# Four-layer graph network on one core: zeroing the adjacency on four queues, and the first layer's input made tile by tile inside the building of the adjacency

## The chip, the cores and the metric

The kernel runs on one core of one Trainium2 chip. The metric is device microseconds of one execution. An engine is named as in the profile: PE is TensorE (PEld its weight loads), DVE is VectorE, ACT is ScalarE, POOL is GpSimd, SP is SyncE, which here only issues DMAs.

## The reference, cut to what matters

Four layers run over 3125 nodes with 128 features and 50000 edges that are sorted by destination. Each layer normalises x, applies a ReLU, and adds its result to x. Only the start matters here:

```python
edge_index = jnp.stack([src, dst])
h = jnp.maximum(_layernorm(x, axis=-1), 0.0)
x = x + _L0_gnn_ref(h, edge_index, ...)      # agg = segment_sum(h[src], dst), then an MLP on h + agg
...
h = jnp.maximum(_layernorm(x, axis=-1), 0.0)
x = x + _L1_gnn_ref(h, edge_index, ...)      # three graph convolutions with the same edges
```

All four layers sum over the same edges. The kernel therefore builds one dense adjacency (how many edges go from node s to node d) and uses it as a matrix.

## The kernel before, in words

**The adjacency.** `A` is an SBUF tensor of 25 tiles, each of 128 partitions x 3200 float16 (6400 bytes a partition). A tile is zeroed in one instruction through a float32 view of 1600 elements (`zeros_of(lo, hi)`). The tiles are numbered 0 to 24. Tiles 22 to 24 first hold scratch arrays of the edge preparation (`PREP_TILES`), so they can be zeroed only when the keys have been transposed out of them (semaphore `s_keyT`).

**The start on each engine, before the change.** SP issues the loads of dst and src (L404, L405), of x into `G` (L408, L411), and of `eps` (L412). POOL makes iotas and an identity, zeroes tiles 13 to 21 in one memset (L535), then waits for `eps` and works out `one_eps` (L538), then waits for the variances and raises them to the power -0.5 (L546: `rstd`, 25 values a partition). DVE zeroes tiles 0 and 1 (L1076), waits for the edges, and prepares keys from them in a chain of small instructions (L1079 to L1099). PE transposes the keys (L745 to L747). DVE meanwhile takes the statistics of x (L1110 to L1117), copies the transposed keys out of PSUM (L1119 to L1132), waits for `rstd`, and makes `shift` (L1134). ACT zeroes tiles 2 to 12 (L587), waits for `s_keyT`, zeroes tiles 22 to 24 (L591), waits for `shift`, and makes the first layer's input: 25 ReLUs over `G`, one a tile (L597).

**Building the adjacency.** The edges form 400 chunks of 125. For each chunk DVE makes two one-hot matrices: `hot_places` (L1143, a tensor_tensor of two SBUF inputs, one for four chunks) and `hot_keys` (L1148, a tensor_scalar, one for each chunk). PE multiplies them (L757) into PSUM. The chunks form 276 units (`UNITS`): 24 of four chunks, 52 of two, 200 of one. For each unit ACT copies the product out of PSUM to float16 `counts` (L605) and DVE adds it to a window of `A` (L1175). DVE makes the hots `AHEAD` = 6 chunks ahead of the chunk whose unit it adds. There are 5 buffers of `counts`, 8 PSUM banks, and 12 buffers of hots. Before the first hot DVE waits for all zeroes (`s_zero`) in the kernel before. PE, ACT and DVE are each a queue in program order: what stands behind a waiting instruction waits with it.

**What comes after.** The sums over `A` (L801, PE) and the four layers; none of that is touched.

Of the kernel before, what the change touches and what calls it, by code (L numbers as in the profile page):

```python
# [8 lines left out]
ALU = mybir.AluOpType  # L9
ACT = mybir.ActivationFunctionType  # L10
# [3 lines left out]
P = 128  # L14
D = 128
N = 3125
TILES = -(-N // P)
NPAD = TILES * P
# [22 lines left out]
WIDE_HOTS = 8  # L41
PREP_TILES = 3
DVE_ZEROS = 2
ACT_ZEROS = 11

PREPARED = 18
WIDE_STEPS = 4
# [6 lines left out]
BLOCKS = 5  # L54
BT = TILES // BLOCKS
# [48 lines left out]
def build(nc, t, ctx):  # L104
    def sem(name):
        return ctx.enter_context(nc.semaphore(name))
# [3 lines left out]
    A = ctx.enter_context(nc.sbuf_tensor("adjacency", [P, TILES, NPAD], FP16))  # L110
# [38 lines left out]
    mean_var = take(TILES * 2)[:, :].rearrange("p (t s) -> p t s", t=TILES)  # L149
    rstd = take(TILES + 1)[:, 0:TILES]  # L150
    shift = take(TILES + 1)[:, 0:TILES]
# [19 lines left out]
    G = G_flat.rearrange("p (t f) -> p t f", t=TILES)  # L171
# [92 lines left out]
    s_iota16 = sem("iota16_made")  # L264
    s_ident = sem("ident_made")
    s_zero = sem("a_zeroed")
    s_prep = sem("dve_prep")
    s_keyT = sem("keys_transposed")
    s_keysb = sem("keys_in_sbuf")
# [19 lines left out]
    s_rs = sem("rstd_ready")  # L289
    s_sh = sem("shift_ready")  # L290
    s_h = sem("h_block_ready")
# [96 lines left out]
        return parts_of(p)[:, ds(c, 1), k, :, :].rearrange("p a t f -> p (a t f)")  # L388

    W = NPAD + P  # L390

    def diagonal(a, b):

# [9 lines left out]
    def _(sp):  # L403
# [5 lines left out]

        sp.wait_ge(s_misc, 1)  # L410
        sp.dma_start(G[0:LAST, TILES - 1, :], t["x"][(TILES - 1) * P:N, :]).then_inc(s_x, 16)  # L411
        sp.dma_start(one_eps, t["L0_gnn_eps"].partition_broadcast(P).rearrange("p a b -> p (a b)")).then_inc(s_eps, 16)  # L412

        sp.wait_ge(s_acc, BUILT)
# [50 lines left out]
        for l in range(2):  # L465
# [10 lines left out]
            with sp.Fori(0, SLICES // 2) as i:  # L476
                c = i * 2
# [36 lines left out]
        sp.wait_ge(s_fin[0], 16 * 4)  # L514
        sp.wait_ge(s_fin[1], 16 * 2)

    def zeros_of(lo, hi):

        return A32[:, lo * NPAD // 2:hi * NPAD // 2]

    @block.gpsimd
    def _(pool):
        pool.memset(G[:, TILES - 1, :], 0.0).then_inc(s_misc, 1)
        pool.iota(iota_i, [[1, KEYS]], base=0, channel_multiplier=0).then_inc(s_iota, 1)
        pool.iota(iota_each_i.rearrange("p (n c) -> p n c", c=GROUP), [[1, P], [0, GROUP]], base=0,
                  channel_multiplier=0).then_inc(s_iota, 1)
        pool.memset(ident, 0.0).then_inc(s_ident, 1)
        pool.wait_ge(s_ident, 1)
        pool.affine_select(out=ident, in_=ident, compare_op=ALU.not_equal, fill=1.0, base=0,
# [2 lines left out]
        pool.memset(ones16, 1.0).then_inc(s_ones16, 1)  # L532
        pool.wait_ge(s_ident, 2)
        pool.tensor_copy(ident16, ident).then_inc(s_ident, 1)
        pool.memset(zeros_of(DVE_ZEROS + ACT_ZEROS, TILES - PREP_TILES), 0.0).then_inc(s_zero, 1)  # L535
        pool.wait_ge(s_ident, 4)
        pool.wait_ge(s_eps, 16)
        pool.tensor_scalar(one_eps, one_eps, 1.0, 1.0 / LN_SCALE, ALU.add, ALU.mult).then_inc(s_misc, 1)  # L538
# [44 lines left out]
    def _(act):  # L583
        act.preload_act_table(ACT.Copy)
        act.wait_ge(s_ones, 2)
        for tt in range(DVE_ZEROS, DVE_ZEROS + ACT_ZEROS):
            last = act.activation(zeros_of(tt, tt + 1), zero.broadcast_to([P, NPAD // 2]), ACT.Copy)  # L587
# [3 lines left out]
            last = act.activation(zeros_of(tt, tt + 1), zero.broadcast_to([P, NPAD // 2]), ACT.Copy)  # L591
        last.then_inc(s_zero, 1)

        act.wait_ge(s_sh, BLOCKS)
        for c in range(BLOCKS):
            for tt in range(c * BT, (c + 1) * BT):
                last = act.activation(G[:, tt, :], G[:, tt, :], ACT.Relu,  # L597
                                      bias=shift[:, tt:tt + 1], scale=rstd[:, tt:tt + 1])
            last.then_inc(s_h, 1)

        for u, (k, m) in enumerate(UNITS):
            act.wait_ge(s_out, k + m)
            if u >= COUNTS:
                act.wait_ge(s_acc, u - COUNTS + 1)
            act.activation(counts[:, u % COUNTS, :], psum[:, u % BANKS, 0:KEYS], ACT.Copy).then_inc(s_cnt, 1)  # L605

        def flat(v):
            return v.rearrange("p t f -> p (t f)")
# [414 lines left out]
    def _(dve):  # L1023
# [49 lines left out]
            dve.sem_inc(s_ad[g], 16)  # L1073
        dve.memset(ones, 1.0).then_inc(s_ones, 1)
        dve.memset(zero, 0.0).then_inc(s_ones, 1)
        dve.memset(zeros_of(0, DVE_ZEROS), 0.0).then_inc(s_zero, 1)  # L1076
        dve.wait_ge(s_edges, 32)

        link(dve.tensor_copy(dst_f, dst_i))  # L1079
# [45 lines left out]
        for m in (4, 2, 1):  # L1125
# [4 lines left out]
            link(dve.tensor_scalar(base_odd[:, here], bases[:, :, 1], float(PAIR), None, ALU.mult))  # L1130
            dve.tensor_tensor(base_pair[:, here], bases[:, :, 0], base_odd[:, here], ALU.add).then_inc(s_base, 1)
        dve.tensor_scalar(wide, widest, float(WIN), None, ALU.is_ge).then_inc(s_keysb, 1)  # L1132
        dve.wait_ge(s_rs, BLOCKS)
        dve.scalar_tensor_tensor(out=shift, in0=mean_var[:, :, 0], scalar=-1.0, in1=rstd, op0=ALU.mult,  # L1134
                                 op1=ALU.mult).then_inc(s_sh, BLOCKS)
        dve.wait_ge(s_keysb, 7)
        dve.wait_ge(s_base, 3)
        dve.wait_ge(s_iota16, 2)
        dve.wait_ge(s_zero, 3)

        def hot_places(b, chunk):

# [7 lines left out]
        def hot(k):  # L1150

            b = k % HOTS
            if k % GROUP == 0 and k >= HOTS:

                dve.wait_ge(s_out, k + GROUP - HOTS)
            elif k >= HOTS:
                dve.wait_ge(s_out, k + 1 - HOTS)
            if k % GROUP == 0:
                hot_places(b, k)
            hot_keys(b, k).then_inc(s_hk, 1)  # L1160
# [9 lines left out]
        def add(u, lo):  # L1170
            dve.wait_ge(s_cnt, u + 1)
            if u:
                dve.wait_ge(s_acc, u)
            win = A[:, :, ds(lo, WIN)]
            dve.tensor_tensor(win, win, counts[:, u % COUNTS, :].rearrange("p (t w) -> p t w", w=WIN),  # L1175
                              ALU.add).then_inc(s_acc, 1)

        for k in range(AHEAD):
            hot(k)
        for k in range(CHUNKS):  # L1180
            u = UNIT_OF[k]
            first, m = UNITS[u]
            if k == first and u % LOADED == 0:
                lows = first_destinations(u)
            if k + AHEAD < CHUNKS:
                hot(k + AHEAD)
            if k == first + m - 1:
                add(u, lows[u % LOADED])
        dve.wait_ge(s_acc, BUILT - 1)
        dve.wait_ge(s_hk, CHUNKS)  # L1190

# [399 lines left out]
```

## Time and profile before

| | |
|---|---|
| median of 3 runs | 1521.45 us (1520.79 to 1523.45) |
| profiled execution, its own time | 1519.52 us |
| its span in the profile | 1517.4 us |
| busy over the span | PE 87%, DVE 67%, ACT 35%, POOL 5% |
| granted TensorE clock, mean | 0.90 |

The span runs from the first instruction to the last; the execution's own time is 2.1 us longer. The shares are averages over stages with different limits: the change lies in the first stage (the preparation) and in the stage behind it (the building of the adjacency), so those stages are read by themselves. A row of the timeline gives the start, the duration, the engine, the line and the shapes of one instruction or of a run of equal ones, and in brackets how long the engine had been idle before and what released it. An engine that waits for a lock, and not for a semaphore, shows as busy: its instruction is then long.

### The profile page before, as it was taken

How to read it: one execution, taken by the hardware profiler on the slowest of the kernel's cores; microseconds unless marked ns; L12 is line 12 of the kernel's file. 1: busy time of each engine (PE TensorE's matmuls, PEld its weight loads, DVE VectorE, ACT ScalarE, POOL GpSimd, SP SyncE). 2: the span in 40 equal slices, each digit the busy share in tenths (PEclk: the TensorE clock that was granted, in tenths of full speed). 3: DMA queues.
4: the chain of work that ended last, by engine and by line, in shares of the span. 5: the costliest groups of instructions: out<-in, count | busy, mean ns of one | idle time of the engine just before them, and what ended most of it. 6: DMA issues, size and time to landing. Idle time of an engine off the chain costs nothing.

```text
span 1517.4 us, 21936 instructions
## 1 busy us (share of the span) xinstructions
PE 1312.7 (87%) x6094; PEld 755.0 (50%) x6094; DVE 1009.6 (67%) x3288; ACT 536.0 (35%) x990; POOL 74.7 (5%) x66
## 2 busy tenths in 40 slices
PE   1677777779886999999599999998999999949998
PEld 1221111146663677777355555554555555437775
DVE  8899888845554433334488878885888888763333
ACT  6445776632222310100343334452334443331000
POOL 5000000001112000000200000000000000030000
PEclk9987555579998999999699999999999999969999
DMA  2000000043343000010713333341233332590011
GB/s 53 1 0 1 0 1 0 1 140 126 125 156 114 1 0 1 0 44 0 143 39 71 80 81 68 68 103 34 65 72 68 71 79 61 220 339 0 0 35 34
DMA packets 196327, 94.64 MB, mean 62 GB/s; under 512 B 165047, under 2 KB 189854, under 8 KB 196254
## 3 DMA queue, kind: packets, MB, share of 16 engines
q1 hardware_dynamic: 196254, 93.82, 22.4%
q8 instruction: 27, 0.44, 0.1%
q14 instruction: 46, 0.38, 0.1%
HBM read 27.49 MB, written 25.36 MB: 35 GB/s over the span
## 4 chain that ended last, share of the span: by engine, by line
PE 70%; DVE 18%; issue 5%; DVEq 3%; ACT 3%; POOL 1%; DMA 0%; SPq 0%; ACTq 0%; POOLq 0%
PE psum L801 26%; PE psum L963 18%; PE psum L953 18%; DVE adjacency L1175 7%; DVE arena L1148 4%; PE psum L886 2%; DVEq L1175 2%; PE psum L819 1%; DVEq L1164 1%; PE psum L831 1%; PE psum L934 1%; PE psum L825 1%; DVE arena L1273 1%; DVE arena L1271 1%; ACT arena L656 1%
## 5 line engine op out<-in xcount | busy, mean ns | idle before, releaser
L801 PE MATMUL psum<-adjacency,arena 128*128 (+1 forms) x3000 | 433.1, 302 | 38.0 <-issue 15.5
L801 PEld LDWEIGHTS psum<-adjacency,arena 128*128 128x128 f16 x3000 | 292.2, 99 | 168.8 <-issue 52.3
L953 PE MATMUL psum<-arena 128*128 (+1 forms) x800 | 319.6, 501 | 1.6 <-ACT arena L709 1.6
L963 PE MATMUL psum<-adjacency,arena 128*128 128x400 f32 x800 | 315.4, 503 | 3.4 <-DVE adjacency L1473 3.4
L757 PE MATMUL psum<-arena 125*128 125x500 f16 x400 | 193.7, 539 | 85.0 <-DVE arena L1148 77.7
L1473 DVE CUSTOM_DVE_ANT_0 adjacency<-adjacency 128x400 f32<-128x400 f32 x400 | 224.9, 571 | 16.8 <-ACT adjacency L724 6.9
L1466 DVE CUSTOM_DVE_ANT_0 adjacency<-adjacency,psum 128x400 f32<-128x400 f16 x400 | 225.2, 565 | 7.5 <-PE psum L953 5.0
L724 ACT ACTIVATE adjacency<-adjacency,arena 128x400 f32<-128x400 f32 x400 | 209.5, 615 | 46.4 <-DVE arena L1490 46.4
L963 PEld LDWEIGHTS psum<-adjacency,arena 128*128 128x128 f32 x800 | 152.1, 191 | 123.0 <-issue 6.3
L953 PEld LDWEIGHTS psum<-arena 128*128 128x128 f32 x800 | 147.6, 189 | 111.3 <-issue 3.6
L605 ACT ACTIVATE arena<-psum 128x500 f16<-128x500 f32 x276 | 161.6, 587 | 100.6 <-PE psum L757 50.7
L757 PEld LDWEIGHTS psum<-arena 125*128 125x128 f16 x400 | 45.3, 113 | 233.2 <-DVE arena L1148 209.4
L1148 DVE TENSOR_SCALAR arena<-arena 125x500 f16<-125x500 f16 x400 | 129.4, 347 | 23.2 <-issue 22.3
L1175 DVE TENSOR_TENSOR adjacency<-adjacency,arena 128x500 f16 x276 | 115.4, 418 | 9.6 <-ACT arena L605 6.7
L726 ACT ACTIVATE adjacency<-psum 128x400 f32 x16 | 8.0, 503 | 261.1 <-PE psum L963 261.1
L640 ACT ACTIVATE arena<-arena 128x640 f16<-128x640 f32 x15 | 12.4, 828 | 190.2 <-DVE arena L1389 190.2
L656 ACT ACTIVATE arena<-psum,arena 128x128 f32<-128x128 f32 x100 | 37.6, 457 | 100.9 <-PE psum L825 100.9
L1375 DVE TENSOR_TENSOR arena<-psum,arena 128x640 f32<-128x640 f32 x20 | 16.5, 825 | 83.5 <-PE psum L886 83.5
L1365 DVE TENSOR_SCALAR arena<-psum 128x320 f32<-128x320 f32 x40 | 19.7, 492 | 75.6 <-PE psum L801 74.1
L1453 DVE TENSOR_SCALAR adjacency<-adjacency 128x2000 f16<-128x2000 f16 x80 | 54.1, 676 | 0.0
L1143 DVE TENSOR_TENSOR arena<-arena 125x512 f16<-125x512 f16 x100 | 42.1, 421 | 0.0
L1271 DVE TENSOR_TENSOR arena<-psum,arena 128x512 f32<-128x512 f32 x25 | 17.3, 692 | 35.7 <-PE psum L819 33.0
(167 smaller groups left out, 815.9 us busy)
## 6 DMA issues: line engine op xcount, KB each, us to landing
adjacency_by_src<-adjacency SPq DMA_DIRECT2D x5, 4000.0 KB, 12.8
adjacency<-adjacency_by_src SPq DMA_DIRECT2D x2, 8000.0 KB, 22.4
x_after_l<-arena SPq DMA_DIRECT2D x10, 320.0 KB, 4.9
arena<-x_after_l SPq DMA_DIRECT2D x10, 320.0 KB, 3.6
arena<-in_x SPq DMA_DIRECT2D x8, 320.0 KB
adjacency<-adjacency_by_src SPq DMA_DIRECT2D x1, 2400.0 KB, 10.8
adjacency<-adjacency_by_src SPq DMA_TRANSPOSE x80, 4.3
out<-arena SPq DMA_DIRECT2D x4, 320.0 KB, 2.6
```

What stands on the lines that cost most here:

```text
L605: act.activation(counts[:, u % COUNTS, :], psum[:, u % BANKS, 0:KEYS], ACT.Copy).then_inc(s_cnt, 1)
L656: last = act.activation(gel[:, k, :], psum[:, 6, k * P:(k + 1) * P], ACT.Gelu, bias=beta[:, k:k + 1], scale=gamma[:, k:k + 1])
L724: act.activation(Z[b][:, j, :], Z[b][:, j, :], ACT.Exp, bias=neg_top[:, ds(c, 1)]).then_inc(s_e, 1)
L757: pe.matmul(psum[:, u % BANKS, 0:KEYS], hot_slo[:, k % HOTS // GROUP, :, k % GROUP], hot_key[:, k % HOTS, :], start=(k == first), stop=(k ...
L801: last = pe.matmul(psum[:, bank, 0:HALF], parts_of(p)[:, tt // BT, k, tt % BT, :], A[:, tt, ds(c * BW + h * HALF, HALF)], start=start, sto ...
L953: pe.matmul(psum[:, j % SBANKS, 0:SW], HT[:, j * P:(j + 1) * P], HT[:, ds(c * SW, SW)], start=True, stop=True).then_inc(s_s, 1)
L963: pe.matmul(psum[:, 5 + b, 0:SW], H[:, j, :], Z[b][:, j, :], start=(j == 0), stop=(j == TILES - 1))\
L1148: return dve.tensor_scalar(hot_key[:, b, :], iota16[0:EC, :], keyT[:, ds(chunk, 1)], None, ALU.is_equal)
L1175: dve.tensor_tensor(win, win, counts[:, u % COUNTS, :].rearrange("p (t w) -> p t w", w=WIN), ALU.add).then_inc(s_acc, 1)
L1453: dve.tensor_scalar(mask[:, SBANKS * h:SBANKS * (h + 1), :], Ab[b][:, j:j + SBANKS, :], 1.0, None, ALU.min).then_inc(s_mask, 1)
L1466: dve.tensor_tensor_reduce(Z[b][:, j, :], mask[:, j % (2 * SBANKS), :], psum[:, j % SBANKS, 0:SW], 1.0, 0.0, ALU.mult, ALU.max, rowmax[:, ...
L1473: dve.tensor_tensor_reduce(Z[b][:, j, :], Z[b][:, j, :], Ab[b][:, j, :], 1.0, 0.0, ALU.mult, ALU.add, rowsum[:, b, j:j + 1]).then_inc(s_p, 1)
```

## The change

Zeroing is divided anew. DVE keeps tiles 0 and 1, ACT takes tiles 2 to 14 and, after the transposes, 22 to 24 as before. POOL zeroes tiles 15 and 16, and does so ahead of the identity. A new DMA on SP's queue copies tile 0, once it is zero, into tiles 17 to 21. DVE's wait for the zeroes moves from ahead of the first hot to behind the first six chunks' hots, and now has three semaphores. The 25 ReLUs leave their place ahead of the units: tile t is made right behind the count of unit t + 8. DVE's `shift` moves from ahead of the hots to behind the addition of unit 4, and takes its wait for POOL's `rstd` along.

```diff
-ACT_ZEROS = 11
+POOL_ZEROS = 2
+DMA_ZEROS = 5
+ACT_ZEROS = 13
+H_FIRST = 8
+SHIFT_AT = 4
...
 (SP)
         sp.dma_start(G[0:LAST, TILES - 1, :], t["x"][(TILES - 1) * P:N, :]).then_inc(s_x, 16)
+        sp.wait_ge(s_zsrc, 1)
+        sp.dma_start(A[:, ZEROS_AT:ZEROS_AT + DMA_ZEROS, :],
+                     A[:, 0:1, :].broadcast_to([P, DMA_ZEROS, NPAD])).then_inc(s_zdma, 16)
         sp.dma_start(one_eps, t["L0_gnn_eps"]...).then_inc(s_eps, 16)
...
 (POOL)
+        pool.memset(zeros_of(POOL_AT, POOL_AT + POOL_ZEROS), 0.0).then_inc(s_zero, 1)
         pool.memset(ident, 0.0).then_inc(s_ident, 1)
...
-        pool.memset(zeros_of(DVE_ZEROS + ACT_ZEROS, TILES - PREP_TILES), 0.0).then_inc(s_zero, 1)
         pool.wait_ge(s_ident, 4)
         pool.wait_ge(s_eps, 16)
...
 (ACT)
-        act.wait_ge(s_sh, BLOCKS)
-        for c in range(BLOCKS):
-            for tt in range(c * BT, (c + 1) * BT):
-                last = act.activation(G[:, tt, :], G[:, tt, :], ACT.Relu,
-                                      bias=shift[:, tt:tt + 1], scale=rstd[:, tt:tt + 1])
-            last.then_inc(s_h, 1)
         for u, (k, m) in enumerate(UNITS):
             ...
             act.activation(counts[:, u % COUNTS, :], psum[:, u % BANKS, 0:KEYS], ACT.Copy).then_inc(s_cnt, 1)
+            tt = u - H_FIRST
+            if tt == 0:
+                act.wait_ge(s_sh, BLOCKS)
+            if 0 <= tt < TILES:
+                done = act.activation(G[:, tt, :], G[:, tt, :], ACT.Relu, bias=shift[:, tt:tt + 1],
+                                      scale=rstd[:, tt:tt + 1])
...
 (DVE)
-        dve.wait_ge(s_rs, BLOCKS)
-        dve.scalar_tensor_tensor(out=shift, ...).then_inc(s_sh, BLOCKS)
...
-        dve.wait_ge(s_zero, 3)
...
         for k in range(AHEAD):
             hot(k)
+        dve.wait_ge(s_zsrc, 1)
+        dve.wait_ge(s_zero, 2)
+        dve.wait_ge(s_zdma, 16)
         for k in range(CHUNKS):
             ...
             if k == first + m - 1:
                 add(u, lows[u % LOADED])
+                if u == SHIFT_AT:
+                    dve.wait_ge(s_rs, BLOCKS)
+                    dve.scalar_tensor_tensor(out=shift, ...).then_inc(s_sh, BLOCKS)
```

On DVE, at the start of the building of the adjacency, this stands before the change. L1132 is the last instruction of the key preparation, L1134 makes `shift`, L1143 and L1148 make the hots, L1164 loads the destinations of the first units into registers, L1175 is the first addition.

```order
L1132 TENSOR_SCALAR arena<-arena 1x1
L1134 SCALAR_TENSOR_TENSOR arena<-arena 128x25 [waits rstd_ready]
L1143 TENSOR_TENSOR arena<-arena 125x512 [waits iota16_made,a_zeroed,bases_in_sbuf,keys_in_sbuf]
L1148 TENSOR_SCALAR arena<-arena 125x500 x4
L1143 TENSOR_TENSOR arena<-arena 125x512
L1148 TENSOR_SCALAR arena<-arena 125x500 x2
L1164 TENSOR_LOAD arena
L1148 TENSOR_SCALAR arena<-arena 125x500 x2
L1143 TENSOR_TENSOR arena<-arena 125x512
L1148 TENSOR_SCALAR arena<-arena 125x500 x2
...
L1175 TENSOR_TENSOR adjacency<-adjacency,arena 128x25x20
```

The same place on DVE after the change, with that kernel's line numbers (L1146 is the end of the key preparation, L1153 and L1158 make the hots, L1185 is the addition, L1204 makes `shift`):

```order
L1146 TENSOR_SCALAR arena<-arena 1x1
L1153 TENSOR_TENSOR arena<-arena 125x512 [waits iota16_made,bases_in_sbuf,keys_in_sbuf]
L1158 TENSOR_SCALAR arena<-arena 125x500 x4
L1153 TENSOR_TENSOR arena<-arena 125x512
L1158 TENSOR_SCALAR arena<-arena 125x500 x2
L1174 TENSOR_LOAD arena [waits zeros_copied,a_zeroed,first_tiles_zeroed]
L1158 TENSOR_SCALAR arena<-arena 125x500 x2
L1153 TENSOR_TENSOR arena<-arena 125x512
L1158 TENSOR_SCALAR arena<-arena 125x500 x2
...
L1185 TENSOR_TENSOR adjacency<-adjacency,arena 128x25x20
L1204 SCALAR_TENSOR_TENSOR arena<-arena 128x25 [waits rstd_ready]
```

The wait for `rstd` is gone from ahead of the hots and stands behind the fifth addition (the rows of the first four are left out); the wait for the zeroes stands behind six chunks' hots; four more hots lie between it and the first addition, as they lay between the register load and the first addition before.

On SP, at the start of the program, this stands before the change (L411 loads the last, short tile of x; L412 loads `eps`):

```order
L408 DMA arena<-in_x 128x5x128 x4
L408 DMA arena<-in_x 128x4x128
L411 DMA arena<-in_x 53x128 [waits small_constants_ready]
L412 DMA arena<-in_L_gnn_eps 128x1
L415 DMA arena<-in_L_gnn_W 128x512 [waits chunk_added]
```

After the change, L420 is the copy of zeroes and L422 loads `eps`:

```order
L415 DMA arena<-in_x 128x5x128 x4
L415 DMA arena<-in_x 128x4x128
L418 DMA arena<-in_x 53x128 [waits small_constants_ready]
L420 DMA adjacency<-adjacency 128x5x3200 [waits first_tiles_zeroed]
L422 DMA arena<-in_L_gnn_eps 128x1
L425 DMA arena<-in_L_gnn_W 128x512 [waits chunk_added]
```

The copy of zeroes stands behind the loads of x and ahead of the load of `eps`, for which POOL waits before it makes `rstd`.

## Rows read from the trace of the kernel before

**Rows 1.** Chain that ended last, 0 to 50 us, in order: start us, us, what

```profile
6.11 10.27 DVE adjacency L1079
...
31.44 4.35 POOL arena L546
...
36.10 9.73 ACT arena L597 x25
```

**Rows 2.** Timeline, first 25 us, POOL and DVE

```profile
3.04 0.20 POOL L527 MEMSET arena<- 128x128 f32 x1
...
3.38 2.73 DVE L1076 MEMSET adjacency<- 128x3200 f32 x1 [0.62 <-issue]
...
3.76 0.29 POOL L534 CAST arena<-arena 128x128 f16<-128x128 f32 x1
3.99 12.10 POOL L535 MEMSET adjacency<- 128x14400 f32 x1
...
6.02 10.34 DVE L1079 CAST adjacency<-adjacency 100x500 f32<-100x500 int32 x1
...
20.34 0.42 DVE L1093 CAST adjacency<-adjacency 100x500 f32<-100x500 int32 x1
```

**Rows 3.** Timeline of DVE, 31 to 47 us

```profile
31.11 0.18 DVE L1117 TENSOR_SCALAR arena<-arena 128x25 f32<-128x25 f32 x1
...
34.44 0.13 DVE L1132 TENSOR_SCALAR arena<-arena 1x1 int32<-1x1 f32 x1
35.88 0.18 DVE L1134 SCALAR_TENSOR_TENSOR arena<-arena 128x25 f32<-128x25 f32 x1 [1.31 <-POOL arena L546]
36.09 0.42 DVE L1143 TENSOR_TENSOR arena<-arena 125x512 f16<-125x512 f16 x1
...
39.80 0.60 DVE L1148 TENSOR_SCALAR arena<-arena 125x500 f16<-125x500 f16 x2
46.53 0.42 DVE L1175 TENSOR_TENSOR adjacency<-adjacency,arena 128x500 f16 x1 [6.13 <-ACT arena L605]
```

**Rows 4.** Timeline, 1326 to 1361 us: DVE beside POOL's additions to the adjacency

```profile
1326.64 2.60 POOL L579 TENSOR_TENSOR adjacency<-adjacency,arena 128x1280 f16<-128x1280 f16 x1 [577.25 <-DMA adjacency<-adjacency_by_src]
...
1327.33 1.93 DVE L1540 TENSOR_SCALAR arena<-arena 128x8 f32<-128x8 f32 x1
...
1359.79 1.12 POOL L579 TENSOR_TENSOR adjacency<-adjacency,arena 128x384 f16<-128x384 f16 x1 [1.94 <-DMA adjacency<-adjacency_by_src]
1360.06 0.87 DVE L1063 TENSOR_TENSOR arena<-arena 128x5 f32<-128x5 f32 x1
```

**Rows 5.** Windows: us, busy time of each engine, PEclk, DMA share, GB/s

```profile
9.00:10.00 1.00, 0.00 (x0) 0.00 (x0) 1.00 (x1) 1.00 (x2) 1.00 (x1) 1.00 0.40 80
...
318.00:326.00 8.00, 8.00 (x61) 5.76 (x60) 0.00 (x1) 2.02 (x2) 0.00 (x0) 1.00 1.02 413
1308.00:1324.00 16.00, 16.00 (x45) 8.93 (x44) 11.78 (x48) 10.91 (x22) 0.00 (x0) 0.91 1.02 422
```

**Rows 6.** DMA issues, whole span: KB each where known, median us from issue to landing

```profile
adjacency<-adjacency_by_src SPq DMA_TRANSPOSE x80, 4.3
...
arena<-in_L_gnn_b SPq DMA_DIRECT2D x2, 0.5 KB, 2.1
...
arena<-in_L_gnn_eps SPq DMA_DIRECT2D x1, 0.5 KB, 5.2
```

**Rows 7.** Timeline of ACT, first 33 us

```profile
2.81 15.79 ACT L587 ACTIVATE adjacency<-arena 128x1600 f32<-128x1600 f32 x11 [0.80 <-DVE arena L1075]
28.23 4.38 ACT L591 ACTIVATE adjacency<-arena 128x1600 f32<-128x1600 f32 x3 [9.63 <-PE psum L747]
```

**Rows 8.** Groups by line, 46.5 to 87 us: busy us, mean ns | idle before us

```profile
L605 ACT ACTIVATE arena<-psum 128x500 f16<-128x500 f32 x25 | 14.7, 587 | 26.2 <-PE psum L757 26.0
```

**Rows 9.** Groups by line, 87 to 99 us: busy us, mean ns | idle before us

```profile
L605 ACT ACTIVATE arena<-psum 128x500 f16<-128x500 f32 x13 | 7.6, 587 | 5.3 <-PE psum L757 5.2
...
L1175 DVE TENSOR_TENSOR adjacency<-adjacency,arena 128x500 f16 x13 | 5.3, 409 | 0.0
```

More of the change, by code:

```diff
@@ L266, in build @@
     s_zero = sem("a_zeroed")
+    s_zsrc = sem("first_tiles_zeroed")
+    s_zdma = sem("zeros_copied")
     s_prep = sem("dve_prep")
@@ L390, in build @@
     W = NPAD + P
+    ZEROS_AT = DVE_ZEROS + ACT_ZEROS + POOL_ZEROS
     def diagonal(a, b):
@@ L515, in _ @@
         sp.wait_ge(s_fin[1], 16 * 2)
+    POOL_AT = DVE_ZEROS + ACT_ZEROS
+    assert ZEROS_AT + DMA_ZEROS == TILES - PREP_TILES
     def zeros_of(lo, hi):
@@ L605, in _ @@
             act.activation(counts[:, u % COUNTS, :], psum[:, u % BANKS, 0:KEYS], ACT.Copy).then_inc(s_cnt, 1)
+            tt = u - H_FIRST
[4 more added lines that the diff above has]
+                                      scale=rstd[:, tt:tt + 1])
+                if tt % BT == BT - 1:
+                    done.then_inc(s_h, 1)
         def flat(v):
@@ L1075, in _ @@
         dve.memset(zero, 0.0).then_inc(s_ones, 1)
-        dve.memset(zeros_of(0, DVE_ZEROS), 0.0).then_inc(s_zero, 1)
+        dve.memset(zeros_of(0, DVE_ZEROS), 0.0).then_inc(s_zsrc, 1)
         dve.wait_ge(s_edges, 32)
@@ L1132, in _ @@
         dve.tensor_scalar(wide, widest, float(WIN), None, ALU.is_ge).then_inc(s_keysb, 1)
-        dve.wait_ge(s_rs, BLOCKS)
-        dve.scalar_tensor_tensor(out=shift, in0=mean_var[:, :, 0], scalar=-1.0, in1=rstd, op0=ALU.mult,
-                                 op1=ALU.mult).then_inc(s_sh, BLOCKS)
         dve.wait_ge(s_keysb, 7)
@@ L1188, in _ @@
                 add(u, lows[u % LOADED])
+                if u == SHIFT_AT:
+                    dve.wait_ge(s_rs, BLOCKS)
+                    dve.scalar_tensor_tensor(out=shift, in0=mean_var[:, :, 0], scalar=-1.0, in1=rstd, op0=ALU.mult,
+                                             op1=ALU.mult).then_inc(s_sh, BLOCKS)
         dve.wait_ge(s_acc, BUILT - 1)
```

## The prediction

> **What bounds the kernel now.** The chain that ended last comes first, because only what stands in it costs time. In its first 50 us three pieces are long: a DVE cast of 10.27 us, a POOL instruction of 4.35 us and 25 ACT ReLUs of 9.73 us [rows 1]. The first addition to the adjacency, L1175, begins at 46.53 us [rows 3]. From there DVE is the bound of the building: from 87 to 99 us its additions wait for nothing, while ACT idles 5.3 us of the 12 [rows 9]. The PE-bound layers behind it are untouched. So the question is how much earlier the first addition begins, and whether the building still runs at DVE's pace.
>
> The timeline then says why each piece is long. The cast L1079 lasts 10.34 us. An equal cast, L1093 (same shape, same types), lasts 0.42 [rows 2]. It is not waiting for data: the DMA stream has all but ended at 10 us (80 GB/s from 9 to 10, [rows 5]), yet the cast ends at 16.36, just behind POOL's memset of nine tiles, which ends at 3.99 + 12.10 = 16.09 [rows 2]. The same is seen twice elsewhere: a DVE tensor_scalar of 8 elements takes 1.93 us and ends at 1329.26, POOL's L579 beside it ends at 1329.24; a two-input tensor_tensor of 5 elements takes 0.87 and ends at 1360.93, POOL's at 1360.91 [rows 4]. So some DVE instructions, with one or two inputs in SBUF, stand until POOL's instruction is over. DVE's memset L1076 (2.73 us for 3200 elements) is not one of them: the memset of 128 elements on POOL takes 0.20, POOL's 14400 take 12.10, which is 0.83 ns an element throughout [rows 2], and DVE's costs as much an element beside POOL's work.
>
> **The change part by part.** All times are of the profiled execution.
>
> *The cast.* POOL now zeroes 3200 elements a partition: 0.20 + 3072 x 0.83 ns = 2.8 us, from 3.1 us (where L527 stood) to 5.9. Its small instructions move behind it; they took from 3.04 to 4.05 [rows 2], so they end near 6.9. DVE's memset ends at 6.11 as before, since POOL's memsets don't slow it. The cast follows: at 6.5 if it slips in at once, at 7.3 if POOL's last small ones hold it. I take **6.9 instead of 16.36: 9.5 us earlier** (9.1 to 9.9). The chain behind it holds no other wait that could take this up: the statistics need x, and the stream of x ended near 10 us while they start 7.9 us behind the cast, near 15; the transposes need POOL's identity, ready near 7. From the end of the cast to the end of L1132 it is 34.57 - 16.36 = 18.2 us [rows 2, 3], so L1132 ends at 25.1.
>
> *The wait for `rstd`.* Before, DVE idles 1.31 us for POOL's L546 and then makes `shift`; the first hot begins at 36.09, 1.5 us behind the end of L1132 [rows 3]. Now the first hot follows L1132 at about 25.15. `shift` itself (0.18, [rows 3]) costs its 0.2 us later, behind the addition of unit 4; its wait is over by then.
>
> *POOL's power, now beside the hots.* L546 takes 4.35 us [rows 1] and reads and writes SBUF. Before, DVE copied out of PSUM meanwhile. Now it needs the variances, ready 31.29 - 16.36 = 14.9 us behind the cast [rows 2, 3], at 21.8, and `eps`, whose load stands behind the copy of zeroes. That copy moves 128 x 5 x 6400 bytes = 4.1 MB. No copy from SBUF to SBUF is in the trace. The nearest rows are the store and the reload of the same tiles, 413 and 422 GB/s [rows 5], so about 9.8 us; it starts when x has drained, near 9.5, and with a microsecond for landing it ends near 20.5. `eps` follows near 21. So the power runs from about 22.2 to 26.5 and, by [rows 4], holds the hots of both kinds from 25.15 to 26.5: **1.4 us**. The bounds are 0 (if POOL gets no hold on DVE's back-to-back hots) and 4.35 (if `eps` lands a few us later and the whole power falls on the hots).
>
> The Trainium skill (DMA: Bandwidth & Descriptors, "Where 436 GB/s comes from") says that transfers from SBUF to SBUF are bound by the fabric at 435 GB/s, not by HBM; by that estimate the copy takes 9.4 us, and the sum stays the same, as the variances come later than `eps` anyway. No run here shows that rate yet.
>
> *The wait for the zeroes.* ACT's 13 tiles take 13 x 15.79/11 = 18.7 us, to 21.5; the keys are transposed by 28.2 - 9.5 = 18.7, so tiles 22 to 24 follow without a gap and end 4.38 later [rows 7], at 25.9. DVE comes to this wait behind six chunks' hots; ten chunks' take 4.3 us [rows 3], so six about 2.5, and DVE is there near 27.7 or later. The copy ended at 20.5, POOL's tiles at 5.9. Nothing is waited for; the margin is 1.8 us for ACT and 7 for the copy. If that cover is gone, each microsecond of lateness counts in full.
>
> *The ReLUs.* Before, the hots of ten chunks end at 40.40, and DVE idles 6.13 us until ACT has made 25 ReLUs and one count [rows 3]. Now ACT is free at 25.9, and the count of unit 0 needs only four chunks' hots, done (in the same proportion) about 1.7 us behind the first; DVE arrives at the addition 4.3 us behind the first hot [rows 3]. **The 6.1 us go.** The ReLUs return inside the building, at 9.73/25 = 0.39 us each [rows 1]. Sixteen fall on units of four chunks, where ACT idles 26.2/25 = 1.05 us a unit [rows 8]: hidden. Nine fall on the first units of two, where it idles 5.3/13 = 0.41 [rows 9]: just hidden, and a count there is made three units ahead of its addition, so a lag of a few tenths reaches no addition.
>
> *The sum.* First hot 25.15, held 1.4, first addition 4.3 later: 30.85 instead of 46.53, 15.7 us earlier; less 0.2 for `shift` inside the building: **15.5 us** (9.5 + 1.5 - 1.4 + 6.1 - 0.2). The profiled execution took 1519.52, so 1504.0. The median of the runs shown is 1.9 us higher, 1521.45, and against it the forecast is **1506.0 us**. Two tenths of a per cent, 3 us, is about what a measurement of this kernel can tell from no change.
>
> **The rivals.**
>
> *The power falls on the hots whole.* That happens if `eps` lands at 25 or later. For it: a load of `eps` of 0.5 KB took 5.2 us behind x, where another of that size took 2.1 [rows 6], so a load does wait for what is queued ahead of it. Against it: the copy has some 4 us to spare. It costs 3 us more: 1509.0. A rule of the Trainium skill speaks for it (DMA: Bandwidth & Descriptors, "Queues, rings and completion order"): a DMA's semaphore lands only after all earlier writes of the same DMA engine, so `eps` can't be seen before the copy is done; the two `eps` rows agree.
>
> *The copy runs at half the rate*, since SBUF is both read and written. Then it takes 19.5 us and lands near 30; DVE stands at the zeroes from 27.7 to 30, `eps` comes near 31, and the power holds DVE some 4 us more among the last four hots. First addition near 30 + 1.9 + 4.1 = 36.0: gain 10.3, 1511.1. Nothing in the trace speaks for a halving but that no such copy is in it.
>
> *ACT becomes the bound.* If the counts and ReLUs do not fit between the additions, all 9.73 us come back: gain 5.8, 1515.7. Against it are the idle times of [rows 8, 9].
>
> *The cast was not held by POOL*, and stays at 16.36. Then the gain is 1.5 + 6.1 - 0.2 = 7.4: 1514. Against it are the four rows of [rows 4].
>
> *The copy is so slow that it ends on the other side.* The slowest DMA form here, the transposes, moves 128 x 5 x 400 x 2 bytes = 0.51 MB in 4.3 us [rows 6], 119 GB/s. At that rate the copy takes 34.4 us and lands near 45; the first addition comes at 45 + 1.9 + 4.1 = 51: 4.5 us later than before, with `shift` 4.7, 1526. It decides from a landing at 40.5 on, a rate under 132 GB/s. A plain copy of 6400-byte rows is far nearer to the store and the reload, so this is unlikely.
>
> **How the numbers follow.** I give the likeliest case 0.68 (1503 to 1508: cast 6.5 to 7.3, hold 0 to 3 us, and the 2.7 us over which the runs shown differ), the whole power on the hots 0.13, the half-rate copy 0.08, ACT 0.04, the unmoved cast 0.03, the slow copy 0.04. The range from 1503 to 1511.5 takes in the first three and leaves out about 0.15. All cases but the slow copy are faster by more than 3 us; between them and it, a copy a little quicker than 132 GB/s would be no change: faster 0.93, same 0.03, slower 0.04.
>
> **What the profile of the changed kernel would show.** The cast of dst lasts under 1.3 us and ends near 7. The first hot follows the key preparation at once. A DVE instruction among the first hots lasts 1 to 4 us and ends with POOL's power. DVE's register load shows no idle time for the zeroes. ACT's counts and ReLUs alternate from unit 8 to 32, with no addition waiting for ACT. The first addition stands near 31, the L801 equivalents and all behind them 15 us earlier at their old durations. The forecast is wrong if DVE idles ahead of the register load (the copy, or ACT's zeroes), if POOL's power starts near 25 or later, or if additions wait for ACT between units 24 and 33.

## The result and the profile after

| | before | after |
|---|---|---|
| median of 4 runs each, one chip | 1521.12 us (1519.66 to 1523.45) | 1502.36 us (1500.07 to 1504.20) |
| ratio, 95% interval | | 0.9883 (0.9867 to 0.9899) |
| profiled execution, its own time | 1519.52 us | 1502.0 us |
| its span | 1517.4 us | 1500.2 us |

The kernel is 18.8 us faster by the medians and 17.5 us by the two profiled executions. The forecast was 1506.0 us, with a range from 1503 to 1511.5; the median lies 0.6 us below the lower end of that range.

The timeline of after, first 13 us, of POOL, DVE and SP's DMA issues. It answers to [rows 2]:

```profile
3.04 2.76 POOL L540 MEMSET adjacency<- 128x3200 f32 x1
...
6.02 0.36 DVE L1093 CAST adjacency<-adjacency 100x500 f32<-100x500 int32 x1
...
6.52 1.45 SPq L420 DMA_DIRECT2D adjacency<-adjacency  x1
8.02 1.38 SPq L422 DMA_DIRECT2D arena<-in_L_gnn_eps  x1
```

The cast that took 10.34 us takes 0.36 and ends at 6.38 instead of 16.36: 10.0 us earlier. POOL's memset is over at 5.80, before it starts.

Windows of after, with the columns of [rows 5]; then two DMA issues of its first 40 us, with the columns of [rows 6]:

```profile
10.00:18.00 8.00, 4.29 (x21) 3.96 (x21) 7.76 (x31) 8.00 (x7) 0.00 (x0) 1.00 1.01 357
18.00:20.00 2.00, 0.20 (x2) 0.00 (x0) 1.97 (x18) 2.00 (x3) 0.00 (x0) 1.00 0.87 289
...
22.00:24.00 2.00, 0.00 (x0) 0.00 (x0) 1.90 (x9) 2.00 (x2) 0.00 (x0) 1.00 0.22 55
```

```profile
adjacency<-adjacency SPq DMA_DIRECT2D x1, 4000.0 KB, 17.3
...
arena<-in_L_gnn_eps SPq DMA_DIRECT2D x1, 0.5 KB, 16.0
```

The copy of zeroes keeps the 16 DMA engines full at 357 GB/s, where the store and the reload of [rows 5] ran at 413 and 422 at the same share. From 18 us on the share falls, to 0.87 and, from 22 us on, to 0.22; the rows do not say whether fewer engines work then or each of them less. Issued at 6.52, the copy lands at 23.8; `eps`, issued at 8.02, lands at 24.0.

The timeline of after, 21 to 37 us, answers to [rows 3]:

```profile
21.35 4.37 ACT L604 ACTIVATE adjacency<-arena 128x1600 f32<-128x1600 f32 x3
...
24.42 4.39 POOL L559 TENSOR_TENSOR arena<-arena 128x25 f32<-128x25 f32 x1
24.44 0.13 DVE L1146 TENSOR_SCALAR arena<-arena 1x1 int32<-1x1 f32 x1
24.61 0.42 DVE L1153 TENSOR_TENSOR arena<-arena 125x512 f16<-125x512 f16 x1
24.95 1.12 DVE L1158 TENSOR_SCALAR arena<-arena 125x500 f16<-125x500 f16 x4
...
26.33 0.60 DVE L1158 TENSOR_SCALAR arena<-arena 125x500 f16<-125x500 f16 x2
...
28.40 0.61 DVE L1158 TENSOR_SCALAR arena<-arena 125x500 f16<-125x500 f16 x2 [1.47 <-issue]
...
29.77 0.41 DVE L1185 TENSOR_TENSOR adjacency<-adjacency,arena 128x500 f16 x1
...
36.91 0.18 DVE L1204 SCALAR_TENSOR_TENSOR arena<-arena 128x25 f32<-128x25 f32 x1
```

Three things are to be seen. The first hot follows the key preparation at once, at 24.61. POOL's power (L559) lies beside the hots from 24.42 to 28.81, and none of them is longer than it was before. And ahead of the hots of the seventh chunk DVE idles 1.47 us. At the same place before, in the timeline of [rows 3], it idled 0.53:

```profile
38.94 0.61 DVE L1148 TENSOR_SCALAR arena<-arena 125x500 f16<-125x500 f16 x2 [0.53 <-issue]
```

The first addition begins at 29.77, 16.76 us earlier than in [rows 3].

The chain of after that ended last, 20 to 31 us, says what that idle time hangs on (start us, us, what):

```profile
21.45 3.85 ACT adjacency L604 x3
25.30 0.78 DVE arena L1158 x3
26.07 0.33 DVEq L1174
...
26.93 1.47 issue
```

It runs through ACT's zeroes (the last ends at 25.72) and the register load L1174, which stands behind DVE's wait for the zeroes. The view of that line gives the shortest, median and longest of its 14 loads in ns, and the first and last start:

```profile
L1174 DVEq TENSOR_LOAD <-arena x14: 1843/2284/2531, 25.8 to 280.8; - x14
```

The first load starts at 25.8, just behind ACT's last zero; whether it waits for that zero is tried below. The building itself, by groups of lines from 29.7 to 99 us, with the columns of [rows 9]:

```profile
L611 ACT ACTIVATE arena<-psum 128x500 f16<-128x500 f32 x52 | 30.5, 586 | 31.9 <-PE psum L771 31.9
L1185 DVE TENSOR_TENSOR adjacency<-adjacency,arena 128x500 f16 x51 | 20.9, 410 | 0.0
...
L616 ACT ACTIVATE arena<-arena 128x128 f32<-128x128 f32 x25 | 12.1, 485 | 0.0
```

All 25 ReLUs (L616) lie in this stretch, ACT still idles 31.9 us for PE, and no addition (L1185) waits. The first sum over the finished adjacency, in the timeline of PE, before and in after:

```profile
314.07 1.25 PE L801 MATMUL psum<-adjacency,arena 128*128 128x320 f16 x4 [7.25 <-ACT arena L632]
...
297.45 0.98 PE L815 MATMUL psum<-adjacency,arena 128*128 128x320 f16 x3 [7.25 <-ACT arena L646]
```

That is 16.62 us earlier, 0.14 less than at the first addition; `shift`, 0.18 us long, now stands inside the building.

### The profile page after: what moved, and what is told of

Its sections match the earlier page's. It is cut to its first block, busy times and chain, and to the rows that moved or that the text cites. A ratio compares the mean times of both kernels' runs of the same rounds, so it can differ in the third digit from the quotient of the medians.

```text
span 1500.2 us, 21939 instructions
## 1 busy us (share of the span) xinstructions
PE 1311.0 (87%) x6094; PEld 754.3 (50%) x6094; DVE 999.6 (67%) x3288; ACT 538.0 (36%) x992; POOL 65.3 (4%) x66
## 4 chain that ended last, share of the span: by engine, by line
PE 71%; DVE 17%; issue 5%; ACT 4%; DVEq 3%; POOL 0%; DMA 0%; SPq 0%; ACTq 0%
PE psum L815 26%; PE psum L977 18%; PE psum L967 18%; DVE adjacency L1185 7%; DVE arena L1158 4%; PE psum L900 2%; DVEq L1185 2%; PE psum L833 1%; DVEq L1174 1%; ACT adjacency L600 1%; PE psum L845 1%; PE psum L948 1%; PE psum L839 1%; DVE arena L1290 1%; DVE arena L1288 1%
## 5 line engine op out<-in xcount | busy, mean ns | idle before, releaser
L967 PE MATMUL psum<-arena 128*128 (+1 forms) x800 | 319.6, 501 | 1.6 <-ACT arena L723 1.6
L977 PE MATMUL psum<-adjacency,arena 128*128 128x400 f32 x800 | 315.4, 503 | 3.5 <-DVE adjacency L1490 3.5
L977 PEld LDWEIGHTS psum<-adjacency,arena 128*128 128x128 f32 x800 | 152.1, 191 | 122.9 <-issue 6.1
L967 PEld LDWEIGHTS psum<-arena 128*128 128x128 f32 x800 | 147.6, 189 | 111.3 <-issue 3.6
L1158 DVE TENSOR_SCALAR arena<-arena 125x500 f16<-125x500 f16 x400 | 128.6, 343 | 24.2 <-issue 23.2
L1185 DVE TENSOR_TENSOR adjacency<-adjacency,arena 128x500 f16 x276 | 114.9, 416 | 3.4 <-issue 1.1
L1153 DVE TENSOR_TENSOR arena<-arena 125x512 f16<-125x512 f16 x100 | 41.7, 417 | 0.0
```

The source lines that it names most:

```text
L967: pe.matmul(psum[:, j % SBANKS, 0:SW], HT[:, j * P:(j + 1) * P], HT[:, ds(c * SW, SW)], start=True, stop=True).then_inc(s_s, 1)
L977: pe.matmul(psum[:, 5 + b, 0:SW], H[:, j, :], Z[b][:, j, :], start=(j == 0), stop=(j == TILES - 1))\
L1153: dve.tensor_tensor(hot_slo[:, b // GROUP, :, :], iota_each, sloT[:, ds(chunk, GROUP)].unsqueeze(1).broadcast_to([EC, P, GROUP]), ALU.is_e ...
L1158: return dve.tensor_scalar(hot_key[:, b, :], iota16[0:EC, :], keyT[:, ds(chunk, 1)], None, ALU.is_equal)
```

## The experiments

All runs together, in us. "Behind" is the span less the start of the first sum, that is all work that no kernel here changes on purpose. The experiments were run in three groups, each on one chip beside the kernel before: `relu_only`, `zero_only`, `late_wait` and `pool4` (median of before 1520.7); `after_again`, `late_again`, `pool_add` and `h_single` (1520.2); `late_same`, `after_pad` and `zero_eps` (1519.9). Each ratio is to the kernel before of the same group. `zero_eps`, `pool_add` and `h_single` were run once and have no ratio; they are read by their profiles.

| kernel | median | ratio, 95% | first hot | first addition | first sum | behind |
|---|---|---|---|---|---|---|
| before | 1521.12 | | 36.09 | 46.53 | 314.07 | 1203.3 |
| after | 1502.36 | 0.9883 (0.9867 to 0.9899) | 24.61 | 29.77 | 297.45 | 1202.8 |
| `after_again` | 1501.49 | 0.9870 (0.9852 to 0.9888) | 24.61 | 29.77 | 297.50 | 1203.2 |
| `relu_only` | 1511.95 | 0.9944 (0.9924 to 0.9963) | 34.61 | 38.84 | 306.57 | 1201.0 |
| `zero_only` | 1510.95 | 0.9940 (0.9920 to 0.9961) | 28.92 | 39.44 | 307.05 | 1201.2 |
| `zero_eps` | 1509.71 | | 26.05 | 36.57 | 304.22 | 1203.7 |
| `late_wait` | 1505.28 | 0.9902 (0.9881 to 0.9923) | 24.61 | 28.85 | 297.12 | 1206.7 |
| `late_again` | 1505.78 | 0.9897 (0.9879 to 0.9916) | | 28.85 | 297.15 | 1206.7 |
| `late_same` | 1502.89 | 0.9884 (0.9862 to 0.9907) | | 28.85 | 296.58 | 1205.1 |
| `after_pad` | 1506.48 | 0.9909 (0.9888 to 0.9930) | | 29.78 | 298.05 | 1210.6 |
| `pool4` | 1505.56 | 0.9897 (0.9877 to 0.9917) | 26.98 | 31.33 | 299.10 | 1205.4 |
| `pool_add` | 1505.77 | | 24.61 | 32.39 | 300.97 | 1203.0 |
| `h_single` | 1502.78 | | 24.61 | 29.77 | 297.53 | 1203.5 |

**Each part alone.** `relu_only` is the kernel before with the ReLUs tile by tile and `shift` behind the addition of unit 4; the zeroing and its wait stay as they were.

```diff
 (before)
-        for c in range(BLOCKS): ... 25 ReLUs ahead of the units
+            tt = u - H_FIRST    # ReLU tt behind the count of unit u
...
-        dve.wait_ge(s_rs, BLOCKS); shift     # ahead of the hots
+                if u == SHIFT_AT: dve.wait_ge(s_rs, BLOCKS); shift
```

> Only the second half of the change: the zeroing is that of the kernel before, the ReLUs are made tile by tile behind the counts and DVE's shift behind the fifth addition. Theory (the two halves each cut a piece of the chain): the cast still lasts 10.3 us and ends at 16.4, the key preparation ends at 34.6, the first hot follows at 34.65 and the first addition 4.3 us later, at 39.0 instead of 46.5; with 0.2 us for shift inside the building about 7.3 us faster than before, near 1514. POOL's power runs from 31.4 to 35.8 beside the first hots: by the theory that it does not hold them, L1153's counterpart lasts 0.42 us; by the rival that it does, it lasts over 1 us and ends at 35.8, and the gain is 6.2 us. A second rival, that the ReLUs slow the building, would leave a gain of under 5 us.

Its DVE timeline, and POOL's power in it:

```profile
6.03 10.35 DVE L1082 CAST adjacency<-adjacency 100x500 f32<-100x500 int32 x1
...
31.45 4.42 POOL L548 TENSOR_TENSOR arena<-arena 128x25 f32<-128x25 f32 x1 [15.03 <-DVE arena L1120]
...
34.61 0.42 DVE L1143 TENSOR_TENSOR arena<-arena 125x512 f16<-125x512 f16 x1
34.95 1.12 DVE L1148 TENSOR_SCALAR arena<-arena 125x500 f16<-125x500 f16 x4
...
38.84 0.41 DVE L1175 TENSOR_TENSOR adjacency<-adjacency,arena 128x500 f16 x1
```

The cast stands, 1.48 us of the wait for `rstd` and the 6.13 us of the ReLUs are gone, and the power, which ends at 35.87, does not hold the hots that lie beside it from 34.61 on. The first addition is 7.7 us earlier.

`zero_only` is the other half: the changed kernel with ReLUs and `shift` where they were.

> Only the first half of the change: the zeroing is divided anew, with the copy ahead of the load of eps, but the ReLUs stand ahead of the units and DVE waits for rstd ahead of the first hot. Theory (the halves are not independent: the copy delays eps, and so rstd, and so here the first hot): cast ends at 6.4, eps lands at 24, the power ends at 28.8, the first hot comes at 29.1, the ReLUs end at 38.8, the first addition at 39.5 instead of 46.5: 7 us faster than before, near 1514. Rival (the halves add up: this one is worth the whole gain less that of the other half, 18.8 - 7.3): 11.5 us faster, near 1509.6.

Its DVE timeline:

```profile
28.79 0.19 DVE L1147 SCALAR_TENSOR_TENSOR arena<-arena 128x25 f32<-128x25 f32 x1 [4.22 <-POOL arena L559]
...
39.44 0.42 DVE L1187 TENSOR_TENSOR adjacency<-adjacency,arena 128x500 f16 x1 [6.08 <-ACT arena L618]
```

The cast is short here too, but DVE then waits 4.22 us for `rstd` instead of 1.31, because `eps` comes only behind the copy. The two parts gain 7.7 and 7.1 us at the first addition, together 14.8 against the 16.8 of the whole: they are not additive, since moving `shift` also hides the lateness of `eps`. `zero_eps` is `zero_only` with the load of `eps` ahead of the copy:

```diff
 (zero_only, SP)
+        sp.dma_start(one_eps, t["L0_gnn_eps"]...).then_inc(s_eps, 16)
         sp.wait_ge(s_zsrc, 1)
         sp.dma_start(A[...], A[:, 0:1, :].broadcast_to(...)).then_inc(s_zdma, 16)
-        sp.dma_start(one_eps, t["L0_gnn_eps"]...).then_inc(s_eps, 16)
```

> zero_only with the load of eps issued ahead of the copy of zeroes. Theory (in zero_only the copy delays eps, so rstd, so the first hot): eps lands near 12, the power starts with the variances at 21.3 and ends at 25.7, the first hot comes at 25.9 instead of 28.9, the ReLUs end at 35.7 and the first addition comes at 36.4 instead of 39.4. Rival (the power was late for another reason, such as POOL's own queue): first addition at 39.4 again.

Its timelines of POOL and of DVE:

```profile
21.47 4.34 POOL L559 TENSOR_TENSOR arena<-arena 128x25 f32<-128x25 f32 x1 [9.57 <-DVE arena L1130]
...
25.91 0.19 DVE L1147 SCALAR_TENSOR_TENSOR arena<-arena 128x25 f32<-128x25 f32 x1 [1.32 <-POOL arena L559]
...
36.57 0.42 DVE L1187 TENSOR_TENSOR adjacency<-adjacency,arena 128x500 f16 x1 [6.09 <-ACT arena L618]
```

The power now waits for the variances, DVE's wait is 1.32 again, and the first addition comes 2.87 us earlier. So the late copy did cost that much where `shift` stands ahead of the hots, and nothing where it is moved. With the 0.9 us that the next experiment finds, the parts add up: 7.7 + 7.1 + 2.9 - 0.9 = 16.8.

**Where DVE waits for the zeroes.** `late_wait` moves DVE's three waits for the zeroes behind the register load, to ahead of the first addition.

```diff
 (after, DVE)
-        dve.wait_ge(s_zsrc, 1); dve.wait_ge(s_zero, 2); dve.wait_ge(s_zdma, 16)   # behind six chunks' hots
...
             if k == first + m - 1:
+                if u == 0: the same three waits
                 add(u, lows[u % LOADED])
```

> The changed kernel with DVE's three waits for zeroes moved on, from ahead of the register load to ahead of the first addition. Theory (DVE's queue, running ahead of its engine, stands at these waits until ACT's last zero at 25.7 and only then starts the register load, which leaves the engine idle 1.47 us instead of 0.53): idle time ahead of the seventh chunk's hot falls to about 0.5 us and the first addition comes at 28.8 instead of 29.8; 0.9 us faster than the changed kernel. Rival (the 1.47 us is the register load's own, or POOL's power beside it): idle time and first addition as in the changed kernel.

Its DVE timeline:

```profile
27.47 0.61 DVE L1158 TENSOR_SCALAR arena<-arena 125x500 f16<-125x500 f16 x2 [0.54 <-issue]
...
28.85 0.41 DVE L1185 TENSOR_TENSOR adjacency<-adjacency,arena 128x500 f16 x1
```

The view of the register load shows its first start 0.9 us earlier, with the same length:

```profile
L1174 DVEq TENSOR_LOAD <-arena x14: 1843/2284/2535, 24.9 to 280.5; - x14
```

The idle time at the register load is 0.54 again and the first addition 0.92 us earlier. So in the changed kernel the zeroes do hold DVE: not its engine, which still has hots to make, but the register load, which takes 2.5 us and is started late. Yet the whole is 3 us slower than the changed kernel had been on another chip, which neither theory had. Run again beside the changed kernel:

> The changed kernel once more, unchanged, so that late_wait can be set against it on one chip. Theory (the time behind the building varies by a few us with where the granted clock is low behind an idle stretch, whatever the start does): first addition at 29.8, first sum over the adjacency at 297.4, a median 15 to 19 us under the kernel before. Rival (the difference of 2.9 us between the medians of late_wait and of the changed kernel is one of the two chips): this median comes out near 1505 and level with late_wait.

> late_wait once more, beside the changed kernel on one chip. Theory (the 0.9 us gained at the first addition reach the end, but lie under the variation behind the building): first addition at 28.8, first sum near 297.1 to 296.5, a median within 1.5 us of the changed kernel's. Rival (this kernel meets the low clock in the attention layers each time, as its profile did, where 3 us went): a median 2 to 3 us over the changed kernel's, and a low granted clock behind the first attention layer again.

The loss repeats, 4.3 us between the medians, so the rival of `after_again`, a difference between chips, falls. Most of it lies in the attention layers, far behind the change: in the timelines of PE, from the first matmul of L967 to the end of the last of L977, they take 573.7 us in `after_again` and 577.0 in `late_again`. First the page's head and its DMA queues, then what DVE waited for without a releaser from 480 to 1500 us (us in total, times, longest), of `after_again`:

```profile
span 1500.7 us, 21939 instructions
...
q14 instruction: 47, 0.38, 0.1%
```

```profile
DVE arena L1499 <- issue: 6.9, 5, 2.9
```

The same of `late_again`:

```profile
span 1503.8 us, 21940 instructions
...
q14 instruction: 56, 0.46, 0.1%
```

```profile
DVE arena L1500 <- issue: 15.2, 5, 4.6
```

In `late_again` there are nine packets more in the row of instructions, and DVE idles 8.3 us longer at one line, in both kernels five times in front of the same reduction; of these 8.3 us some 3.3 reach the length of the attention layers. One instruction more was executed, and it is DVE's: its trace has 5449 there, against 5448 in the changed kernel, since one wait more stands by itself. Two kernels test that: `late_same` drops a wait of `late_wait` that another already covers, `after_pad` gives the changed kernel a wait that is long over.

```diff
 (late_wait, DVE)
                 if u == 0:
-                    dve.wait_ge(s_zsrc, 1)
 (after, DVE)
         dve.wait_ge(s_zdma, 16)
+        dve.wait_ge(s_keysb, 7)
```

> late_wait with one wait fewer on DVE (that for DVE's own tile of zeroes, which the wait for the copy of that tile includes), so that DVE's program is as long as in the changed kernel. Theory (late_wait's 4 us were lost because its one instruction more makes DVE fetch code anew at each turn of the attention loop): 46 or 47 packets on the instruction queue q14 instead of 56, DVE idles 6.8 us in all ahead of the slice peak instead of 15, first addition at 28.85, first sum over the adjacency near 297.1, and a median 0 to 1 us under the changed kernel's, near 1501. Rival (the loss hangs on where the waits stand or on when the layers start): 56 packets and a median near 1505.5 again.

> The changed kernel with one more instruction on DVE, a wait that is long fulfilled, ahead of the building, and nothing else. Theory (the length of DVE's program alone costs it): 56 packets on q14, DVE idle 15 us ahead of the slice peak, first addition at 29.8 as before, and a median 3 to 4 us over the changed kernel's, near 1505. Rival (it was not the code's place): 46 packets and a median near 1502.

Of `after_pad` the same two views:

```profile
q14 instruction: 56, 0.46, 0.1%
```

```profile
DVE arena L1500 <- issue: 15.0, 5, 4.5
```

`late_same` is back at 46 packets and 6.8 us of idle time there, and `after_pad`, in which no wait of the changed kernel has moved, is 3.6 us slower beside it on the same chip (1505.72 to 1510.35 against 1501.21 to 1503.98). The three profiles with 5449 instructions on DVE (`late_wait`, `late_again`, `after_pad`) show 56 packets and attention layers of 577.0 to 577.3 us; the ten with 5448 show 46 or 47 packets and 573.7 to 574.4 us. So the instruction too many is the cause of the loss there, about 3 us. In each case it stands ahead of the attention layers, so whether the number of instructions counts or the place to which it moves the later ones was not tried. That DVE stands there until its next instructions are loaded is what these rows suggest; it was not tried by itself either. `late_same` keeps its 0.9 us up to the first sum, but its total is not to be told from the changed kernel's, so no version was shown to beat it.

**Whether POOL's power can hold DVE at all.** `pool_add` puts work of POOL that no result needs behind the power: a memset and four additions of 512 float32.

```diff
 (after, POOL, behind rstd)
+        pool.memset(gel_flat, 0.0).then_inc(s_extra, 1)
+        for i in range(4):
+            pool.wait_ge(s_extra, i + 1)
+            pool.tensor_tensor(gel_flat, gel_flat, gel_flat, ALU.add).then_inc(s_extra, 1)
```

> The changed kernel with added work on POOL that no result needs: behind the power, a memset of 512 float32 and four additions of two SBUF inputs of 512 float32, about 1.2 us each by the 1.5 us that an addition of 640 takes in layer 2, so from 28.8 to some 34.5 us, beside the first units. Theory (what holds DVE is POOL's streaming of operands through SBUF; the power of 25 values streams almost nothing, and so held nothing): hots of both kinds and additions to the adjacency beside these four are stretched, some to over 0.8 us, and the fifth addition comes 2 to 5 us later. Rival (the instructions of the building do not share anything with POOL at all, other than the cast): all of them keep their 0.4 to 0.6 us and the fifth addition stays at 36.6 us.

Its timeline of DVE and POOL:

```profile
28.40 1.57 DVE L1164 TENSOR_SCALAR arena<-arena 125x500 f16<-125x500 f16 x2 [1.47 <-issue]
28.79 4.91 POOL L565 TENSOR_TENSOR arena<-arena 128x512 f32<-128x512 f32 x4
29.89 0.41 DVE L1159 TENSOR_TENSOR arena<-arena 125x512 f16<-125x512 f16 x1
30.23 2.24 DVE L1164 TENSOR_SCALAR arena<-arena 125x500 f16<-125x500 f16 x2
32.39 0.41 DVE L1191 TENSOR_TENSOR adjacency<-adjacency,arena 128x500 f16 x1
32.72 1.38 DVE L1164 TENSOR_SCALAR arena<-arena 125x500 f16<-125x500 f16 x2
```

Pairs of `hot_keys` last 1.4 to 2.2 us instead of 0.60 beside POOL's additions. The first addition to the adjacency comes 2.6 us later and the fifth, which begins at 39.98 instead of 36.58, 3.4 us later, as expected. Beside the power, which lasts 4.4 us, the same pairs keep their 0.60. So `hot_keys` can be held by POOL, and the power does not do it. In one point the expectation failed: it had both kinds of hots and the additions to the adjacency stretched, but the instructions with two inputs, L1159 and L1191, keep their 0.41 us. Each of the two shown starts 0.01 to 0.02 us ahead of one of POOL's additions, and it is POOL's that is then longer, 1.30 us instead of 1.04.

**How much POOL may zero.** `pool4` lets POOL zero four tiles and the copy three (`POOL_ZEROS = 4`, `DMA_ZEROS = 3`).

> The changed kernel with POOL zeroing four tiles instead of two and the copy three instead of five. Theory (the cast is held until POOL's memset ends): the memset of 6400 elements lasts 0.2 + 6272 x 0.83 ns = 5.4 us and ends at 8.5; the cast lasts 2.5 to 3.5 us instead of 0.36 and ends at 8.5 to 9.5; everything up to the first hot comes 2.1 to 3.1 us later; as ACT's zeroes are then done in good time the first addition comes near 31, 1.3 us later than in the changed kernel. Rival (the 10 us of before had another cause than POOL's memset, such as the DMAs in flight): the cast lasts 0.4 us as in the changed kernel and the first addition stays at 29.8 or earlier.

Its timeline:

```profile
3.04 5.43 POOL L540 MEMSET adjacency<- 128x6400 f32 x1
...
6.02 2.72 DVE L1093 CAST adjacency<-adjacency 100x500 f32<-100x500 int32 x1
```

The cast ends at 8.74, 0.27 us behind POOL's memset, as it did behind the memset of 12.10 us in the kernel before: the hold follows the length of the memset. The first addition is 1.56 us later than in the changed kernel.

**Whether ACT has room for the ReLUs among small units.** `h_single` sets `H_FIRST = 100`, so that the ReLUs fall on units of one chunk.

> The changed kernel with tile t's ReLU behind the count of unit t + 100 instead of t + 8, so behind units of one chunk each. Theory (the ReLUs are hidden only where ACT idles as long as one takes, 0.39 us): ACT idles 0.18 us a unit there (35.3 us over 191 counts), so it falls behind by 0.2 us a unit, some 5 us over the 25, of which a small part is taken up by the counts made ahead; additions wait for ACT, and the first sum over the adjacency begins 3 to 5 us later than in the changed kernel. Rival (ACT's lag is taken up anywhere): the first sum begins at 297.4 as before.

The expectation failed: the first sum stands at 297.53, as in the changed kernel. ACT makes its counts ahead, into the 5 buffers, and its lag is taken up there: by the timelines of ACT and DVE the count of unit 105 is done 2.5 us ahead of its addition, that of unit 119 still 1.0 us. The rival that ACT becomes the bound is further off than the prediction had it.

## Why the prediction was right, and by how much its terms were off

The mechanism was right: two of the three waits on the path went and the third, the ReLUs, moved under the building. The sum was 15.5 us; 16.6 came at the first sum. Two of its steps were wrong, in opposite directions. Term by term:

- **The cast**, 9.5 forecast, 10.0 measured. It did not wait for POOL's small instructions; 0.36 us is its whole length.
- **The wait for `rstd`**, 1.5 forecast, 1.48 measured (the first hot follows the key preparation's last end by 0.04 us).
- **The power on the hots**, -1.4 forecast, 0 measured. This step failed: it took from [rows 4] that POOL's power, too, holds such DVE instructions until it is over. `relu_only` and after show hots at their usual 0.60 a pair beside the power; `pool_add` shows `hot_keys` held by additions. What sets the two apart (25 values against 512, or the operation) was not tried. The Trainium skill (SBUF — State Buffer, "SBUF: two separate sides") describes the port pair of VectorE and GpSimd as a lock that one of them has for the whole instruction; the cast here (10.34 and 2.72 us, both up to the end of POOL's memset) and `pool_add` agree, the power's 4.39 us do not.
- **The wait for the zeroes**, 0 forecast, 0.92 measured with `late_wait`. This step failed too, and with it came a sign that the prediction had named for being wrong: DVE idles ahead of the register load for ACT's zeroes. It put DVE's arrival at 27.7, where its engine would be; but DVE's queue runs ahead of its engine (it starts what it can while the engine still works on earlier instructions), and the register load behind the waits started at 25.8, once ACT was done at 25.72, where in `late_wait` it started at 24.9. The 1.8 us of margin were those of the engine, not of the queue.
- **The ReLUs**, 6.1 forecast, all of it measured: from the first hot to the first addition before took 10.44 us, after 5.16, a difference of 5.28, which with the 0.92 lost to the zeroes is 6.2.
- **`shift`**, -0.2 forecast, -0.14 measured between first addition and first sum.

So 10.0 + 1.5 - 0.9 + 6.1 - 0.1 = 16.6. Against the sum the power gives 1.4 back and the zeroes take 0.9, which leaves 0.5, and the cast adds 0.5: that the sum is only 1.1 us off is in part luck. The copy was mis-sized as well: it ran at 357 GB/s, not at the 413 and 422 of the nearest rows nor at the 435 that the prediction quotes, and landed at 23.8, not 20.5, and `eps` at 24.0, not 21. It cost nothing, since the zeroes of ACT come later still and `shift` had been moved; `zero_only` and `zero_eps` show its price without that, 2.87 us. The rival of the whole power on the hots came about: the power lay beside them from 24.42 to 28.81, though `eps` came at 24.0 and not at 25; but it cost nothing, where the rival had it at 3 us more. What the prediction there calls the two `eps` rows are one load of `eps` and one of another tensor. A rule of the Trainium skill (DMA: Bandwidth & Descriptors, "Queues, rings and completion order"), that a semaphore lands behind all earlier writes of its DMA engine, agrees with 23.8 and 24.0.

The remaining 0.9 us of the profiled executions' 17.5, and 2.1 of the medians' 18.8, lie behind the building or outside the span. These 2.1 us, which no term of the sum has, and the 1.1 by which the sum was short, put the median below the range. Behind the building the executions differ among themselves: "behind" runs from 1201.0 to 1205.4 us among the ten profiles with 5448 instructions on DVE, and most of that lies ahead of the attention layers, which take 573.7 to 574.4 us in them. One place of it is a stretch of the first layer in which the granted clock is near its lower level of 1.2 GHz. Windows of 3.9 us at the same work, first of before, then of `relu_only` (columns of [rows 5]):

```profile
338.10:342.00 3.90, 3.90 (x16) 2.34 (x15) 1.76 (x3) 1.15 (x4) 0.36 (x1) 0.57 0.01 4
```

```profile
331.10:335.00 3.90, 3.71 (x26) 2.55 (x25) 2.47 (x6) 1.18 (x5) 0.78 (x2) 1.00 0.02 4
```

PE has 16 matmuls in the one and 26 in the other. In both it had idled 2.0 us for DVE about a microsecond earlier. Why it falls in one execution and not in another stays open, and so does what of the last 2 us belongs to the change.

## What to carry to other kernels

When a short instruction lasts long and ends just behind another engine's, suspect that it was held by that one. What counted here is how long the other instruction is, so most of the long memset was given to ACT and to a DMA, and only as much was left on POOL as ends before the cast begins; not every POOL instruction holds DVE, so each kind is to be measured. Place a wait by what stands behind it in the queue, not by when the engine gets there: a register load behind a wait is late even if the engine has work left. A small load that followed a large copy in the same queue landed with the copy here, so a load that others wait for goes ahead of it. An edit that adds an instruction can cost time far from its place, so the page's row of instruction packets is compared too.

## What the runs showed of the hardware that was not expected

- One more instruction on DVE (5449 executed instead of 5448) cost about 3 us in the attention layers, hundreds of us later (577.0 to 577.3 us instead of 573.7 to 574.4): 56 packets instead of 46 or 47 in the row of instructions, and 15 us of idle time instead of 6.8 in front of one reduction.
- A copy inside SBUF with a source that is read five times ran at 357 GB/s with all DMA engines busy, and the last third of its time, from 18 to 23.8 us, was a tail in which their busy share fell from 0.87 to 0.22.
- POOL's power of 25 values a partition takes 4.4 us and holds none of DVE's hots beside it; POOL's additions of 512 values, 1.0 to 1.3 us each, hold `hot_keys`.
